# Two expert layers: rows scattered to the experts' regions beside the shared expert, and routed tiles loaded by plain transfers

**Trace summary.** How to read it: one execution, slowest core, us unless ns; L and a number is a source line. 1 busy time by engine, 2 the same in 40 slices (tenths; PEclk the granted TensorE clock), 3 DMA queues, 4 the chain that set the end, 5 groups by cost and what they waited for, 6 DMA issues and landing times. The chain is left out here.

```text
span 2101.6 us, 42807 instructions
## 1 busy us (share of the span) xinstructions
PE 1609.3 (77%) x10500; PEld 1266.7 (60%) x10501; DVE 1473.3 (70%) x4342; ACT 776.2 (37%) x1873; POOL 807.5 (38%) x922
## 2 busy tenths in 40 slices
PE   3978999998797636888888837887726788888840
PEld 3867333335687624788888823447724688888840
DVE  5754677776676899666666658876899766666658
ACT  1133555563114231344444412123332354444420
POOL 0001344442000063577777720000054477777730
PEclk9989899999898857999999978898856999999975
DMA  3037333330002041233333353102132133333348
GB/s 112 1 120 246 89 86 89 89 86 0 0 1 77 30 122 44 68 102 102 103 101 102 102 200 121 60 0 67 40 103 62 54 102 102 102 102 102 101 167 286
DMA packets 99357, 191.38 MB, mean 91 GB/s; under 512 B 20856, under 2 KB 55768, under 8 KB 99288
## 3 DMA queue, kind: packets, MB, share of 16 engines
q1 hardware_dynamic: 66068, 109.94, 16.2%
q0 software_dynamic: 27648, 75.53, 11.3%
q10 hardware_dynamic: 5584, 5.25, 0.7%
HBM read 123.53 MB, written 67.11 MB: 91 GB/s over the span
## 5 line engine op out<-in xcount | busy, mean ns | idle before, releaser
L1090 POOL DMA_INDIRECT moe_routed_rows<-xhat,moe_routed_column x288 | 279.3, 970 | 189.6 <-DVE moe_routed_column L935 128.5
L1097 POOL DMA_INDIRECT y_rows<-moe_y,moe_routed_y_column x288 | 284.6, 988 | 91.6 <-issue 67.7
L1274 POOL TENSOR_TENSOR moe_w_lo<-moe_invert_raw,moe_w_hi 128x352 f32 (+3 forms) x128 | 106.3, 865 | 544.9 <-ACT moe_w_hi L1264 544.9
L956 DVE TENSOR_TENSOR moe_routed_xT_lo<-moe_routed_ps_x,moe_routed_xT_hi 128x256 fp32r<-128x256 f32 x288 | 122.2, 424 | 177.1 <-ACT moe_routed_xT_hi L908 177.1
L1039 PE MATMUL moe_routed_ps_h<-moe_w_hi,moe_routed_xT_hi 128*128 x576 | 214.4, 372 | 0.4 <-DVE moe_routed_xT_lo L956 0.4
L1314 PE MATMUL moe_invert_ps_inv<-moe_invert_of,moe_invert_at 128*128 128x144 f32 x512 | 121.6, 375 | 116.4 <-DVE moe_invert_of L1289 111.9
L604 ACT ACTIVATE at_w<-at_s 128x1024 f32<-128x1024 f32 x192 | 155.6, 811 | 127.5 <-PE at_s L664 124.0
L1017 PE MATMUL moe_routed_ps_x<-ident,moe_routed_rows 128*128 128x128 f32 x576 | 120.4, 291 | 94.0 <-DMA moe_routed_rows<-xhat,moe_routed_column 80.9
L1039 PE MATMUL moe_routed_ps_h<-moe_w_hi,moe_routed_xT_lo 128*128 x576 | 186.9, 325 | 0.0
L1039 PE MATMUL moe_routed_ps_h<-moe_w_lo,moe_routed_xT_hi 128*128 x576 | 186.9, 324 | 0.0
L908 ACT CAST moe_routed_xT_hi<-moe_routed_ps_x 128x256 fp32r<-128x256 f32 x288 | 105.8, 367 | 207.1 <-PE moe_routed_ps_x L1017 206.1
(11 more groups left out here) (253 smaller groups left out, 4093.0 us busy)
## 6 DMA issues: line engine op xcount, KB each, us to landing
parts<-pr_parts SPq DMA_DIRECT2D x16, 1024.0 KB, 6.0
sm_sm_combine_rows<-y_rows SPq DMA_DIRECT2D x32, 512.0 KB, 4.0
combine_rows<-y_rows SPq DMA_DIRECT2D x32, 512.0 KB, 6.3
Q_staged<-parts SPq DMA_DIRECT2D x192, 64.0 KB, 2.2
K_staged<-parts SPq DMA_DIRECT2D x192, 64.0 KB, 2.2
moe_invert_raw<-in_w SPq DMA_DIRECT2D x64, 176.0 KB, 2.4
xhat<-moe_shared_rows SPq DMA_DIRECT2D x64, 128.0 KB, 1.7
moe_invert_raw<-in_w SPq DMA_DIRECT2D x64, 88.0 KB
```

The costliest lines, as they stand in the source:

```text
L956: nc.vector.tensor_tensor(xT_lo[q][:, :, :], ps_x[q][:, 0:DIM].rearrange("p (k t) -> p k t", k=KD), xT_hi[q][:, :, :].bitcast(F32), ALU.su ...
L1090: nc.gpsimd.indirect_dma_start(out=rows[p][:, :], out_offset=None, in_=source[:, :], in_offset=bass.IndirectOffsetOnAxis(ap=column[p][:, 0 ...
L1097: nc.gpsimd.indirect_dma_start(out=routed["out"][:, :], out_offset=bass.IndirectOffsetOnAxis(ap=y_column[q][:, 0:1], axis=0), in_=y[q][:, ...
L1274: nc.gpsimd.tensor_tensor(piece(1, j, e), raw[p][j][:, :], piece(0, j, e).bitcast(F32), ALU.subtract).then_inc(low_ready[p][j], 1)
```

**Timings so far.**

| what | before |
|---|---|
| profiled execution, own time | 2103.3 us |
| its span | 2101.6 us |
| TensorE matmul busy | 1609.3 us, 77% |
| VectorE busy | 1473.3 us, 70% |
| ScalarE busy | 776.2 us, 37% |
| GpSimd busy | 807.5 us, 38% |
| mean granted TensorE clock | 0.892 |
| first expert layer: shared, route and invert, routed | 77.2, 140.0, 375.8 us |
| second expert layer: shared, route and invert, routed | 74.9, 137.2, 375.7 us |
| load of a 176 KB piece of the experts' weights, issue to landing | 2.4 us |

**Task.**

```python
def _L1_ffn_ref(x, gate_w, gate_b, w1_shared, w2_shared, w3_shared, w1_routed, w2_routed, w3_routed):
    TOP_K = 4
    logits = jnp.einsum('ed,btd->bte', gate_w, x)
    scores = jax.nn.sigmoid(logits) + gate_b
    weights, indices = jax.lax.top_k(scores, TOP_K)
    weights = weights / weights.sum(-1, keepdims=True)
    shared_out = jax.nn.silu(x @ w1_shared) * (x @ w3_shared) @ w2_shared
    ...
    h3 = jax.nn.silu(h1 * h2)          # h1, h2: x by w1, w3 of each of 16 experts, 256 -> 176
    experts_out = jnp.einsum('btec,ecd->bted', h3, w2_routed)
    routed_out = jnp.einsum('bted,bte->btd', experts_out, router_probs)
    return shared_out + routed_out
...
x = x + 0.5 * _L1_ffn_ref(_layernorm(x, axis=-1), ...)
x = x + _L1_attn_ref(_layernorm(x, axis=-1), ...)
x = x + 0.5 * _L1_ffn_ref(_layernorm(x, axis=-1), ...)
```

**Change tried.** The experts' rows now live in one array in memory, with a region of fixed place for each expert. `Router` works on groups of four tiles: it normalises, turns and scores them, picks the experts, counts by matmul, adds running totals for each expert, and GpSimd at once scatters the group's rows, each with the number of its destination for each expert behind it (272 values), by 16 indirect transfers. This goes on in one block with the shared expert and with the split of the experts' weights (`spread`). The low half of the second weight shares its memory with that block's buffers: it is made at the end of the block, for which the raw weights are loaded a second time. A small table then says for each of 144 tiles at which row it starts and which expert it has. In the routed loop (`routed_tiles`) a tile is loaded by a plain transfer at a start read from the table, and its destinations by another, of one element in each row; only the results still go out by an indirect transfer. `route` and `invert_and_split` are gone. Once, before the first expert layer, spare tiles are filled (`fill_spare`).

```diff
+WAYS, RING = 8, 4
+SLICE = GT * TOP_K
...
+    def apply(self, dve, g):
+        if g >= 2:
+            dve.wait_ge(self.spread[g % 2], 16 * SLICE * (g // 2))
+        for j in range(GT):
+            last = self.norm.apply_tile(self.X, self.rows[g % 2][:, j, 0:DIM], GT * g + j)
+        last.then_inc(self.rows_ready, 1)
...
+    def scatter(self, pool, g):
+        pool.wait_ge(self.slots_ready, g + 1)
+        for k in range(TOP_K):
+            for j in range(GT):
+                self.nc.gpsimd.indirect_dma_start(
+                    out=self.xg[:, :], out_offset=bass.IndirectOffsetOnAxis(ap=self.slot_i[g % 2][:, k, j:j + 1], axis=0),
+                    in_=self.rows[g % 2][:, j, :], in_offset=None).then_inc(self.spread[g % 2], 16)
...
+def spread(nc, sem, name, X, norm, ident, router_tables, slot_no, ebase, ws, raw_of, w13, w2, tile_table, pad_rows,
+           shares, xg):
...
+            @block.vector
+                def slot(n):
+                    if n < TILES:
+                        if n >= 2:
+                            dve.wait_ge(x_turned, n - 1)
+                        norm.apply_tile(X, rows[n % 2], n).then_inc(x_ready, 1)
+                    m = n - 1
+                    if 0 <= m < TILES:
+                        dve.wait_ge(xT_hi_ready, m + 1)
+                        vec.tensor_tensor(xT_lo[m % 2], ps_x[:, 0:DIM].rearrange("p (k t) -> p k t", k=KD),
...
+                def split(e):
+                    for j in range(2):
+                        dve.wait_ge(high_ready, 4 * e + j + 1)
+                        vec.tensor_tensor(w13[1][:, j, e, :], raw[e % 2][j], w13[0][:, j, e, :].bitcast(F32),
+                                          ALU.subtract).then_inc(low_ready, 1)
+                for g in range(GROUPS):
+                    first_half, second_half = halves(g)
+                    router.apply(dve, g)
+                    for n in first_half:
+                        slot(n)
+                    router.choose(dve, g)
+                    if g:
+                        split(2 * g - 2)
+                    for n in second_half:
+                        slot(n)
+                    router.place(dve, g)
+                    if g:
+                        split(2 * g - 1)
...
+                for e in range(2 * GROUPS - 2, 2 * GROUPS):
+                    split(e)
+                for n in range(4 * (GROUPS - 1), 4 * GROUPS):
+                    slot(n)
+                dve.wait_ge(table_turned, 1)
+                vec.tensor_copy(tile_row, router.ps_r[0:1, 0:SLOT_TILES])
+                vec.tensor_copy(tile_expert, router.ps_r[0:1, 2 * P:2 * P + SLOT_TILES])
+                for n in tail:
+                    slot(n)
+                dve.wait_ge(y_added, TILES)
+                for e in range(EXPERTS):
+                    dve.wait_ge(again_loaded[e % 2], 16 * 2 * (e // 2 + 1))
+                    for j in range(2):
+                        last = vec.tensor_tensor(w2[1][0:HK, j, e, :], raw[e % 2][2 + j],
+                                                 w2[0][0:HK, j, e, :].bitcast(F32), ALU.subtract)
+                    last.then_inc(again_used, 1)
...
+            @block.gpsimd
+            def _(pool):
+                for g in range(GROUPS):
+                    router.scatter(pool, g)
+                for p in range(2):
+                    pool.wait_ge(router.spread[p], 16 * SLICE * (GROUPS // 2))
+            @block.sync
+            def _(sp):
+                for e in range(EXPERTS):
+                    if e >= 2:
+                        sp.wait_ge(high_ready, 4 * (e - 1))
+                        sp.wait_ge(low_ready, 2 * (e - 1))
+                    for j in range(4):
+                        sp.dma_start(raw[e % 2][j], raw_of(j, e)).then_inc(raw_loaded[e % 2], 16)
+                sp.wait_ge(starts_ready, 1)
+                _, values = nc.values_load_multi_w_load_instructions(
+                    pad_start[0:1, :], engines=[mybir.EngineType.SP], min_val=0, max_val=REGION - P,
+                    skip_runtime_bounds_check_because="a sum of a region's start and a count of at most TOKENS")
+                for e, value in enumerate(values):
+                    sp.dma_start(xg[bass.ds(value, P), :], pad_rows[e * P:(e + 1) * P, :]).then_inc(padded, 16)
+                for e in range(EXPERTS):
+                    if e < 2:
+                        sp.wait_ge(high_ready, 4 * (EXPERTS - 1 + e))
+                    else:
+                        sp.wait_ge(again_used, e - 1)
+                    for j in range(2):
+                        sp.dma_start(raw[e % 2][2 + j], raw_of(2 + j, e)).then_inc(again_loaded[e % 2], 16)
+                sp.wait_ge(padded, 16 * EXPERTS)
...
+def routed_tiles(nc, sem, name, w13, w2, ident, tile_table, xg, out):
...
+            @block.sync
+            def _(sp):
+                row_of, expert_of = {}, {}
+                def step(u, p):
+                    i = WAYS * u + p
+                    if p == 0:
+                        row_of.update(loads(tile_row, mybir.EngineType.SP, X_ROWS - P, u, 4, WAYS))
+                        expert_of.update(loads(tile_expert, mybir.EngineType.SP, EXPERTS - 1, u, 4, 4))
+                    if live(i, count):
+                        if some(i - RING + 1):
+                            sp.wait_ge(x_turned, i - RING + 1)
+                        sp.dma_start(rows[p % RING][:, :], xg[bass.ds(row_of[p], P), 0:DIM]).then_inc(rows_loaded[p], 16)
+                    if live(i - 4, count):
+                        un, q = back_by(u, p, 4)
+                        if some(16 * un):
+                            sp.wait_ge(y_scattered[q], 16 * un)
+                        sp.dma_start(dest[:, q:q + 1], xg[bass.ds(row_of[p - 4], P), bass.ds(expert_of[p - 4] + DIM, 1)],
+                                     allow_slow_non_contiguous=True).then_inc(dest_loaded[q], 16)
+                run(sp, step, 4)
...
+                    if live(i - 4, count):
+                        n, q = i - 4, (p - 4) % 2
+                        un, qn = back_by(u, p, 4)
+                        before, qb = back_by(u, p, 4 + RING)
                         dve.wait_ge(y_made, n + 1)
-                        if routed:
-                            un, qn = back_by(u, p, lead + 4)
-                            if some(16 * un):
-                                dve.wait_ge(y_scattered[qn], 16 * un)
-                            nc.vector.tensor_copy(y[qn][:, :], ps_y[q][:, 0:DIM]).then_inc(y_ready, 1)
-                            nc.vector.tensor_scalar(y_column[qn][:, :], routed["scatter_rows"][:, bass.ds(n, 1)], 0, None,
-                                                    ALU.add).then_inc(y_filled[qn], 1)
...
+                def step(u, p):
+                    if live(WAYS * u + p - WAYS, count):
+                        pool.wait_ge(y_filled[p], 1)
+                        pool.wait_ge(y_filled[p], u)
+                        nc.gpsimd.indirect_dma_start(
+                            out=out[:, :], out_offset=bass.IndirectOffsetOnAxis(ap=dest[:, p:p + 1].bitcast(I32), axis=0),
+                            in_=y[p % RING][:, :], in_offset=None).then_inc(y_scattered[p], 16)
...
-            expert_tiles(nc, sem, name + "_shared", TILES, w13, w2, ident, xhat,
-                         shared={"X": X, "norm": norm, "logits": logits})
-            route(nc, sem, name + "_route", logits[:, :, :], gate_b[:, :],
-                  (iota16[:, :, :], later[:, :], iota_slot, not_first[:, :]),
...
-            invert_and_split(nc, sem, name + "_invert", iota_slot, pair_no, pad_row, low, high,
-                             gather_rows[:, :], scatter_rows[:, :], inp, w13, w2)
...
-            expert_tiles(nc, sem, name + "_routed", SLOT_TILES, w13, w2, ident, xhat,
-                         routed={"gather_rows": gather_rows, "scatter_rows": scatter_rows,
-                                 "experts": experts, "y": y, "out": y_dram})
...
+            spread(nc, sem, name + "_spread", X, norm, ident,
...
+        routed_tiles(nc, sem, name + "_routed", w13, w2, ident, (tile_row, tile_expert), xg, y_dram)
...
+def fill_spare(nc, sem, xg, pad_rows):
+    filled = sem("spare_filled")
+    with nc.Block() as block:
+        @block.sync
+        def _(sp):
+            sp.dma_start(xg[REGION:X_ROWS, :], pad_rows[EXPERTS * P:(EXPERTS + SPARE) * P, :]).then_inc(filled, 16)
+            sp.wait_ge(filled, 16)
```

More of the change, by code:

```diff
@@ L865, in expert_tiles @@
+def routed_tiles(nc, sem, name, w13, w2, ident, tile_table, xg, out):
+    count = SLOT_TILES
+    tile_row, tile_expert = tile_table
     with ExitStack() as mem:
@@ L867, in sb @@
             return mem.enter_context(nc.sbuf_tensor(f"{name}_{n}", shape, dt))
-        rows = [sb(f"rows{p}", [P, DIM]) for p in range(WAYS)]
+        rows = [sb(f"rows{p}", [P, DIM]) for p in range(RING)]
+        dest = sb("dest", [P, WAYS])
+        y = [sb(f"y{p}", [P, DIM]) for p in range(RING)]
```

(111 more changed lines are left out.)

604 lines of the change are left out of this document (326 added, 278 removed).

**Forecast.** GpSimd's scatters were to pace the new block and TensorE the routed loop: 2098.6 us less 2 x 47 (loop), less 2 x 4.5 (block), plus 12 (spare tiles), about 2008, stated as 2005 us; 8 in 10 between 1950 and 2070.

**After the run.** Change in run time: +2.2%.

The kernel takes 2148.05 us (median of four runs, 2143.91 to 2149.02) against 2099.51 us before: the ratio is 1.0224 with a 95% interval of 1.0205 to 1.0243, so it is slower by 2.2%. The profiled execution has a span of 2147.3 us.

A forecast was written before the change was run, and what follows sets the result against it.

The forecast's parts named there:

- the new block has 128 indirect scatters, at 1.29 us each 165 us: New block of each layer: GpSimd's scatters set its pace; with first group, exposed end and tables 4 to 5 us less.
- The strongest way to a slower kernel: New block: VectorE, not GpSimd, sets the pace, 30 us a group instead of 20.6, about 2155 us; slower overall had 0.09.
- 24 us a group: New block: a milder slowing of its groups, held more likely than 30 us a group, ending near 2060 us.
- The estimate of 14 us until the first scatter: Start of the new block: the first group adds 14 us before GpSimd starts.
- The end, forecast at 41 us: After the last group's place: five VectorE tiles, 12 us, then 32 splits, about 29 us; some 20 us exposed beyond the scatters.
- The routed loop: Routed loop, 144 tiles: TensorE becomes the limit at 2.23 us a tile; 329 us with filling, 47 us less a layer.
- Filling the spare tiles: Once, before the first expert layer: writing 2.2 MB adds about 12 us.

**Why the prediction was wrong.**

**The direction, and the main cause.** Faster was forecast, 2005 us, and 2148 us came out, 2.2% slower than before. The cause is the new block that routes, scatters, computes the shared expert and splits the experts' weights at once: it takes 285.5 and 288.0 us where the blocks that it replaces took 212 us, because each of its groups of four tiles takes 31.2 us (31.6 us in the second layer) while GpSimd's 16 scatters need 20.5 us. Seven groups in two layers at 10.7 us each are 150 us, more than the 103 us that the routed loops give back.

**The step that failed: "the new block has 128 indirect scatters, at 1.29 us each 165 us".** That is a step of its sum: the forecast let GpSimd's scatters pace the new block and took what the other engines do for a group to fit under them. Their work does fit: in the 218.7 us of seven groups no engine but TensorE is busy for more than half, and TensorE for 54%, which is 16.8 us a group. But the engines do their instructions in a fixed order, and in that order they wait for each other in turn. The runs split the 10.7 us:

- 4.2 us a group are a wait for weights. ScalarE had to split an expert's raw weights whose load could start only when VectorE had released one of two raw buffers, and VectorE's release stood behind its choice of experts in the same group; ScalarE stood for 9.3 us at a time with the next tiles behind it. Moving VectorE's split one expert forward, with no more memory and no less work, took all of this wait away: 27.0 us a group, and the kernel at 2081.2 us, 67 us less (14 groups at 4.2 us are 59 us of it). With the loads of 14 experts left out instead it took 2085.0 us, so it was the wait and not the traffic.
- 6.5 us a group are the shared expert's tiles, and the table loads that go with them, within the router's chain of hand-overs. With the earlier split and all tiles moved behind the groups a group took 20.5 us, the scatters' pace (and the kernel 2100.1 us, as the tiles then came on top). With the tiles left in the groups and only the two table loads of 1.28 us a group taken out of ScalarE, by scores from another function, a group took 25.2 instead of 27.0 us and the kernel 2057.1 instead of 2081.2 us: a small part of an engine that was busy for 39% of the stretch, and 70% of it came off the period. The granted clock rose with it, from 0.67 to 0.72, and its share in this isn't known.

The Trainium skill, page "ScalarE activation tables: per-element evaluation and per-set limits", section "What a function is on this engine", says that two functions from different sets lie one table load of 1283 ns apart. By that rule the trace agrees: 1.28 us at each change between the tiles' and the router's function, one of them between TensorE's logits and VectorE's choice. The forecast had no term for it in a group.

**The strongest way to a slower kernel** in the forecast was what came: groups of 30 us, each engine waiting for others in turn, and about 2155 us. Measured were 31.2 us and 2148 us. It was held less likely than 24 us a group, and slower as a whole had a chance of 0.09, with no row behind either. What was missing is one group followed from engine to engine: the order of the queues, and with it the load behind VectorE's split, stands in the code. That 2155 lies so near 2148 is in part luck. It counts eight groups a layer, where seven lie between first scatters; with seven the same sum gives about 2137 us (an estimate, 2005 + 14 x 9.4), and a group was in fact longer than 30 us and the end of the block longer than forecast.

**The first group and the end of the block.** The estimate of 14 us until the first scatter was right (13.9 us). The end, forecast at 41 us (12 us of tiles and 29 us of splits behind reloads), took 53.0 us: the splits behind reloads took 25.5 us (905.2 to 930.7 us), but the part before them 27.4 us instead of 12, as the last two experts' splits with a wait of 1.9 us for ScalarE, the table of tiles with a wait of 2.7 us, and the emptying of the tile pipeline lie there too.

**The routed loop** was right: 329 us a layer was forecast and 324.7 and 324.1 us were measured. With one indirect transfer less in a tile GpSimd, 2.56 us before, is no longer the limit, TensorE is, at 2.2 us, and it no longer waits for rows.

**Filling the spare tiles** was right in size: 12 us forecast, 9.3 us from issue to landing for 2.2 MB.

With a group at 20.5 us and the tiles hidden in it the kernel would have stood at about 2148 - 150 = 1998 us, an estimate, near the forecast. None of the runs reached that; whether any order of these steps does is open. Open is also what share of the 6.5 us the lower clock has: in the seven groups the granted clock was 0.66, between the two levels of 1.2 and 2.4 GHz, against 0.98 in the routed loop, and this wasn't varied by itself.

**What to carry to other kernels.**

When work that ran in separate blocks is interleaved in one, cost it by following one item through all engines in the order in which each does its instructions: busy times that all fit under the slowest engine say only what the pace could be. Look above all for a load whose buffer is released by an instruction that stands behind a wait for the engine that needs the load; a release one step earlier in the queue was worth 67 us here, without another buffer. An interleaving is also paid for in hand-overs and switched tables (here 1.8 us of each group for two table loads), so count them before merging blocks. That fewer and larger pieces would do better was not tried.

**What the runs showed of the hardware.**

- Once nobody waited for the loads, taking their traffic away changed nothing: without the loads of 14 experts (528 KB each, 7.6 MB in a layer) the transfer engines' busy share in the groups was 0.23 instead of 0.36 and the groups took the same 27.0 us. The scatters of rows in the first layer kept a mean of 0.97 us (0.967 to 0.976) with mostly 0.30 us between them in every run, at busy shares from 0.23 to 0.48.
- In the routed loop 144 transfers of 128 single values each, from rows 1088 bytes apart, were added to a layer; in the whole kernel the packets under 512 bytes went from 20,856 to 68,457. The mean busy share of the transfer engines in the loop rose from 0.31 to 0.41, and yet TensorE waited for no transfer there, where it had waited 33.9 us of the first layer's loop for gathered rows before.
- Two steps of 1.28 us on an engine that was busy for 39% of the time were worth 1.8 us of the whole chain's pace, with the granted clock up from 0.67 to 0.72 at once. Idle time of an engine in such a ring is not all slack.
